# The end of a four-layer kernel: residuals off TensorE, three chunks added by GpSimd

**Trace summary.** The page is one execution under the profiler, slowest core; times in us unless marked ns, Lnnn a source line. Parts: engine busy times, 40 slices in busy tenths (PEclk is TensorE's granted clock), DMA queues, the critical chain, the costliest instruction groups (busy, mean ns, idle before and its releaser), DMA issues.

```text
span 380.2 us, 22428 instructions; the slowest of 8 cores (373.6 to 380.2 us)
## 1 busy us (share of the span) xinstructions
PE 348.9 (92%) x8918; PEld 334.6 (88%) x8918; DVE 292.6 (77%) x1660; ACT 259.9 (68%) x1229; POOL 214.1 (56%) x408
## 2 busy tenths in 40 slices
PE   0799988999999999999999899999999998959896
PEld 0587977899999999999999898899999998959785
DVE  2667687768556799876577699988788989998874
ACT  3455677757667677776577787887877776865714
POOL 2467556912541166438733596578545765994740
PEclk9999999999999999999999999999999999998899
DMA  7994311002000200010002000010001002000003
GB/s 175 314 319 133 124 50 32 4 5 45 19 4 4 60 3 3 8 57 7 3 3 61 3 4 4 6 59 4 4 3 61 4 5 47 15 29 4 2 2 111
DMA packets 6872, 17.14 MB, mean 45 GB/s; under 512 B 1776, under 2 KB 3056, under 8 KB 6768
## 3 DMA queue, kind: packets, MB, share of 16 engines
q1 hardware_dynamic: 6688, 15.70, 14.0%
q10 hardware_dynamic: 80, 0.00, 0.0%
HBM read 14.62 MB, written 1.08 MB: 41 GB/s over the span
## 4 chain that ended last, share of the span: by engine, by line
PE 71%; DVE 15%; issue 4%; ACT 4%; DMA 4%; POOL 2%; SPq 0%; DVEq 0%; POOLq 0%; ACTq 0%
PE rnn_bank L564 21%; PE hid_bank L564 20%; PE spike_bank L564 14%; PE y_bank L564 13%; DVE dve_bank L1008 3%; PE hid_bank L677 2%; DVE hid_lo L1120 2%; DMA small<-small_w 2%; DVE u_mem L1045 2%; DMA gates_all<-gates_scratch 1%; DVE minus_kept L1059 1%; DVE h_split L1054 1%; DVE spikes L1048 1%; POOL hid L1240 1%; DVE w_split L1091 1%
## 5 line engine op out<-in xcount | busy, mean ns | idle before, releaser
L564 PE MATMUL rnn_bank<-h_split,wh_split 128*128 128x40 f16 (+3 forms) x3060 | 130.4, 182 | 14.3 <-DVE h_split L1054 5.0
L564 PEld LDWEIGHTS rnn_bank<-h_split,wh_split 128*128 128x128 f16 x3060 | 109.8, 98 | 23.2 <-DVE h_split L1054 8.4
L564 PE MATMUL hid_bank<-stream_split,w_split 128*128 128x128 f16 (+1 forms) x1728 | 119.3, 214 | 4.0 <-DVE act_g L1100 4.0
L564 PEld LDWEIGHTS hid_bank<-stream_split,w_split 128*128 128x128 f16 x1728 | 92.5, 98 | 4.2 <-DVE act_g L1100 4.2
L810 ACT ACTIVATE h_split<-rnn_bank 128x8 f16<-128x8 f32 x255 | 45.0, 176 | 72.2 <-PE rnn_bank L564 69.8
L564 PE MATMUL spike_bank<-spikes,v_split 128*128 128x40 f16 (+3 forms) x2040 | 92.0, 180 | 1.2 <-DVE spikes L1048 0.9
L564 PE MATMUL y_bank<-hid_hi,w_split 128*128 128x128 f16 (+1 forms) x864 | 91.0, 214 | 1.4 <-DVE hid_lo L1120 0.8
L1045 DVE TENSOR_TENSOR u_mem<-spike_bank,minus_kept 128x8 f32<-128x8 f32 x256 | 41.7, 163 | 62.2 <-PE spike_bank L564 57.4
L1240 POOL TENSOR_TENSOR hid<-hid,gates_all 128x256 f32<-128x256 f32 (+1 forms) x72 | 58.3, 812 | 40.1 <-ACT hid L840 20.3
L1251 POOL TENSOR_TENSOR tap_sum<-tap_sum,tap_product 128x128 f32<-128x128 f32 (+2 forms) x114 | 65.5, 584 | 27.2 <-ACT tap_product L863 26.9
L564 PE MATMUL y_bank<-hid_lo,w_split 128*128 128x128 f16 (+1 forms) x432 | 74.9, 214 | 0.0
(11 more groups left out here) (144 smaller groups left out, 455.0 us busy)
## 6 DMA issues: line engine op xcount, KB each, us to landing
rows<-big_w SPq DMA_DIRECT2D x14, 512.0 KB, 8.3
gates_all<-gates_scratch SPq DMA_DIRECT2D x7, 512.0 KB, 4.3
stream<-x_t SPq DMA_DIRECT2D x1, 896.0 KB, 14.6
small<-small_w SPq DMA_DIRECT2D x1, 772.0 KB, 8.6
small<-small_w SPq DMA_DIRECT2D x1, 571.0 KB, 10.6
gates_all<-gates_scratch SPq DMA_DIRECT2D x2, 256.0 KB, 3.6
out_t<-stream SPq DMA_DIRECT2D x2, 256.0 KB, 2.7
small<-small_w SPq DMA_DIRECT2D x1, 384.0 KB, 3.6
```

Source lines behind the costliest of these rows:

```text
L564: last = nc.tensor.matmul(out, w, v, start=first and j == 0, stop=j == len(pairs) - 1, skip_group_check=True)
```

**Timings so far.**

| what | value |
|---|---|
| median of 3 executions (lowest to highest) | 380.56 us (379.91 to 381.48) |
| the profiled execution, its own time | 381.96 us |
| its span on the slowest core, core 3 | 380.2 us |
| spans of the eight cores | 373.6 to 380.2 us |
| busy in the span: PE, DVE, ACT, POOL | 92%, 77%, 68%, 56% |
| ScalarE's table load ahead of the last tanh (L883): start, length | 371.98 us, 1.28 us |
| tanh of LAST (c_t, L789): start, length | 373.28 us, 0.42 us |
| ScalarE's copies of one odd chunk (L878), two operations | 0.62 us |
| VectorE's adds of chunk 8, two operations of 64 tokens: start, length | 376.92 us, 0.48 us |
| four output stores: issue, issue to landing | 0.53 to 0.61 us, 2.3 to 2.9 us |

**Reference program.**

```python
x = x + rnn(x, cond)                    # h = tanh(x_t Wx^T + h Wh^T), 256 steps
x = x + spiking(x, cond)                # membrane u, spike = u > 1, 256 steps
x = x + moe(x, cond)                    # 2 shared and 8 routed experts, top 2
# last layer:
conv = conv_b + sum(x_pad[:, k:k + L] * taps[k] for k in range(32))
proj = conv @ Wp + bp
b_t, c_t = softplus(proj[..., :64]), tanh(proj[..., 64:])
u = x @ Ws + bs
state = decay * state + dt * b_t * u    # over 256 steps
x = x + (c_t * state) @ Wo + bo
```

**Modification.** TensorE no longer writes residuals, and the identity leaves the constants that are loaded. VectorE adds chunks 0, 1, 4, 6, 7 and 8. Chunks 2, 3 and 5 are copied by ScalarE with their bias from PSUM to SBUF buffers that are free by then, and GpSimd adds them to the stream, one operation per chunk. VectorE adds chunks 0 and 1 ahead of the chain of LAST, none inside it, and the rest behind it. ScalarE makes no copy ahead of the table load. The stores are unchanged, but they wait for GpSimd in place of ScalarE.

```diff
-    ... ("out", D), ("identity", P),
+    ... ("out", D),
-        COPIED = range(1, CHUNKS, 2)
+        COPIED = (2, 3, 5)
+        out_temp = {c: (tap_sum[0], *tap_product)[j][:, :, 0:CHUNK_TOKENS[c]] for j, c in enumerate(COPIED)}
...
             if c in COPIED:
-                engine.wait_ge(out_copied, KD * copied_before(c + 1))
+                engine.wait_ge(out_added, copied_before(c + 1))
...
-            def residual(c):
-                if c >= len(out_banks):
-                    wait_out(pe, c - len(out_banks))
-                for mt in range(KD):
-                    products(out_banks[...][:, mt, ...], [(identity, stream[:, mt, in_stream(chunk(c))])], first=mt == 0)
...
             for c in range(CHUNKS):
-                if c in COPIED:
-                    residual(c)
                 outputs(c)
...
             def copy_out(c):
                 act.wait_ge(out_sums, c + 1)
                 for kd in range(KD):
-                    nc.scalar.activation(stream[:, kd, in_stream(chunk(c))], out_banks[...], ACT.Identity, bias=...).then_inc(out_copied, 1)
+                    nc.scalar.activation(out_temp[c][:, kd, :], out_banks[...], ACT.Identity, bias=...).then_inc(out_copied, 1)
             z_copies(LAST_GROUP)
             soften(LAST, 1)
-            copy_out(COPIED[0])
             nc.scalar.preload_act_table_set("gelu_and_others")
             c_copy(LAST_GROUP)
-            for c in COPIED[1:]:
+            for c in COPIED:
                 copy_out(c)
...
             add_out(0)
-            add_out(2)
+            add_out(1)
             dve.wait_ge(soft_done, 4)
...
             scan(LAST, 1)
-            add_out(4)
             dve.wait_ge(scanned, 3)
             dve.wait_ge(post_copied, POST_COPIES * len(GROUPS))
             nc.vector.tensor_tensor(by_time(y_t, LAST), by_time(c_t, LAST), turned(state, LAST), ALU.mult).then_inc(last_read, 1)
-            for c in range(6, CHUNKS):
+            for c in range(2, CHUNKS):
                 if c not in COPIED:
                     add_out(c)
...
+            for c in COPIED:
+                at = stream[:, :, in_stream(chunk(c))]
+                pool.wait_ge(out_copied, KD * copied_before(c + 1))
+                nc.gpsimd.tensor_tensor(at, out_temp[c], at, ALU.add).then_inc(out_added, 1)
```

More of the change, by code:

```diff
@@ L83 @@
     ("cond_tok", KD * P), ("router", 2 * KD * N_ROUTED), ("router_bias", N_ROUTED), ("iota", N_ROUTED),
-    ("taps", KD * TAPS), ("proj", KD * 2 * N_STATE), ("skip", KD * N_STATE), ("out", D), ("identity", P),
+    ("taps", KD * TAPS), ("proj", KD * 2 * N_STATE), ("skip", KD * N_STATE), ("out", D),
     ("proj_bias", 1), ("skip_bias", 1), ("out_bias", KD), ("conv_bias", KD),
@@ L344, in build @@
         proj_bias, skip_bias = part("proj_bias"), part("skip_bias")
-        identity = part("identity")
         out_bias, conv_bias = part("out_bias"), part("conv_bias")
@@ L450, in build @@
         out_sums, out_done, out_stored = sem("out_sums"), sem("out_done"), sem("out_stored")
-        out_copied = sem("out_copied")
+        out_copied, out_added = sem("out_copied"), sem("out_added")
         step = lambda t: slice(B * t, B * (t + 1))
@@ L695, in project @@
                 last.then_inc(post_sums, 1)
-            def residual(c):
-                if c >= len(out_banks):
-                    wait_out(pe, c - len(out_banks))
-                for mt in range(KD):
-                    products(out_banks[c % len(out_banks)][:, mt, 0:CHUNK_TOKENS[c]], [(identity, stream[:, mt, in_stream(chunk(c))])], first=mt == 0)
             def outputs(c):
@@ L709, in outputs @@
                     pe.wait_ge(last_read, 1)
-                if c not in COPIED and c >= len(out_banks):
+                if c >= len(out_banks):
+                    assert c - len(out_banks) not in COPIED
                     wait_out(pe, c - len(out_banks))
                 for mt in range(KD):
-                    last = products(out_banks[c % len(out_banks)][:, mt, 0:CHUNK_TOKENS[c]], [(w_out_dt[:, mt * P:(mt + 1) * P], y_t[:, chunk(c)])], first=mt == 0 and c not in COPIED)
+                    last = products(out_banks[c % len(out_banks)][:, mt, 0:CHUNK_TOKENS[c]], [(w_out_dt[:, mt * P:(mt + 1) * P], y_t[:, chunk(c)])], first=mt == 0)
                 last.then_inc(out_sums, 1)
@@ L877, in copy_out @@
                 for kd in range(KD):
-                    nc.scalar.activation(stream[:, kd, in_stream(chunk(c))], out_banks[c % len(out_banks)][:, kd, 0:CHUNK_TOKENS[c]], ACT.Identity, bias=out_bias[:, kd:kd + 1]).then_inc(out_copied, 1)
+                    nc.scalar.activation(out_temp[c][:, kd, :], out_banks[c % len(out_banks)][:, kd, 0:CHUNK_TOKENS[c]], ACT.Identity, bias=out_bias[:, kd:kd + 1]).then_inc(out_copied, 1)
             z_copies(LAST_GROUP)
             soften(LAST, 1)
-            copy_out(COPIED[0])
             nc.scalar.preload_act_table_set("gelu_and_others")
             c_copy(LAST_GROUP)
-            for c in COPIED[1:]:
+            for c in COPIED:
                 copy_out(c)
@@ L1295 @@
         "taps": rows(cond.T),
-        "proj": rows(a["L3_cond_Wp"]), "skip": rows(a["L3_cond_Ws"]), "out": lay(a["L3_cond_Wo"], D), "identity": np.eye(P, dtype=np.float32),
+        "proj": rows(a["L3_cond_Wp"]), "skip": rows(a["L3_cond_Ws"]), "out": lay(a["L3_cond_Wo"], D),
         "proj_bias": column(a["L3_cond_bp"]), "skip_bias": lay(column(a["L3_cond_bs"]), 1),
```

**After the run.** Change in run time: -0.36%.

The kernel with the change took 379.03 us (median of 20 executions, 378.29 to 381.59) against 381.14 us for the kernel before, executed beside it. The ratio is 0.9964, with a 95% interval of 0.9946 to 0.9982: 1.4 us less (0.7 to 2.1), taken as a share of 380.56 us. The two medians are 2.1 us apart, which is the edge of that interval. The ratio leaves out one disturbed execution of before, at 398.56 us; the median of before holds it.

What follows compares the result with a forecast made beforehand. It took TensorE to bound the end before, and GpSimd's additions and the order of the stores after. The last store 0.75 us earlier, less some 0.1 given back, made 379.9 us, from 378.9 to 381.1.

Steps and rivals of the forecast that it cites:

- TensorE's residuals bounded the end before: Last 11 us: the chain of waits runs through TensorE up to 376.9 us, its last piece holding chunk 7's residual.
- most of the TensorE time taken away would not be collected: End of kernel: over 2 us of TensorE time saved, mostly not collected; GpSimd and the order of the stores take over.
- the smaller load of constants is worth next to nothing: Load of constants without the identity: next to no gain, as the interleaved stages of 358 us are left as they were.
- The step whose size was off: the end: Last stores: the fourth issued at 376.7 in place of 377.47 us, 0.75 us earlier, some 0.1 given back by close stores.
- each addition on GpSimd: GpSimd adding three chunks behind ScalarE's copy of chunk 2 (by 373.5): 0.85 us each, the third ending at 376.1.
- The expectation of a last store that lands only 0.1 us later than before: Behind the last issue: two stores so close together give back some 0.1 us of the 0.75 us gained.
- The rival that I named: GpSimd's additions take 1.2 us each beside VectorE, end at 377.1; last store at 377.8, kernel 380.9 us; no chance of its own.
- the rest of the expected gain: End of kernel: last store issued 0.75 us earlier, some 0.1 given back; kernel at 379.9 us, about 0.2% gained.

**Why the prediction was right, and which step of it missed.**

**What was right.** It said 379.9 us, within 0.5%, from 378.9 to 381.1, and the kernel took 379.03 us at a ratio of 0.9964. That is near the lower edge of the range: the gain, 1.4 us by the ratio, is twice the 0.65 us that were forecast, and it is inside because the range was wide, for the larger part of it comes from a source that the prediction put at nothing. It said that TensorE's residuals bounded the end before, and that most of the TensorE time taken away would not be collected, because GpSimd and the order of the stores take over. Both are borne out. With only the order of the end changed and residuals kept, the time from the first output product to the end of the span stayed at 10.86 us (10.84 before): TensorE was the limit. Without residuals it fell to 10.34 us, while TensorE was rid of four residuals of 0.84 us each (two chunks, one of them with a residual, kept it 1.72 us before, and 0.88 without).

**The step that missed: "the smaller load of constants is worth next to nothing".** By the marks in the traces it is the larger part of the gain. Taking the identity out made each row of the array of constants 15,384 bytes long instead of 15,896, and the load of the recurrent weights, issued at 1.16 us and unchanged in size, landed 1.0 us earlier. The recurrence can't start without it. The first weight load for the spiking layer, in the mean of the eight cores, moved from 17.61 to 16.74 us, and with the identity loaded again, unused, it was back at 17.66. With zeros behind the rows, which restore the old distance and aren't loaded, it stood at 18.04 us on a second chip. With the old number of bytes at the new distance it stood at 17.06 on that chip. In the prediction I argued from the stages being left as they were; but the recurrence is a chain of 256 dependent steps, and the late start was still there at the end of the spiking layer. The last step of the spiking layer was at 321.0 to 321.3 us in the five profiled kernels with the old distance and at 319.9 to 320.4 in the three with the new one (means of eight cores). The single cores say the same with more scatter: among the 64 of the eight profiles, taken within each kernel, a core whose first weight load was 1 us later had its last step 0.8 us later (95%: 0.2 to 1.4).

**The step whose size was off: the end.** I had the fourth store issued 0.75 us earlier and 0.1 of it given back. It was issued 1.0 us earlier, and 0.5 was given back. I let each addition on GpSimd take 0.85 us and put the end of the third 6.7 us behind the first output product; they took 0.73 and 0.70, and the third ended at 6.3. The third store, which needs it, started 0.1 us later, but its turn behind the second store came at the same time: the additions and the issues both ran 0.7 us apart, and the trace doesn't say which held the other stores. Both started from the first addition: chunk 2 opens the first store, its copy stood behind a table load of 1.28 us and tanh, and from there the data of the four stores ran without a gap, at 312 to 363 GB/s, for 1.05 MB. The expectation of a last store that lands only 0.1 us later than before fails when all the data go out together: the time from its issue to the end of the span was 3.25 us in place of 2.75.

**The rival that I named**, additions of 1.2 us beside VectorE, did not occur: 0.73 us, and 1.40 for two.

**The main cause of the measured outcome.** Marks in the traces, averaged over the eight cores, give two sources for the 1.4 us that the ratio shows: 0.9 to 1.0 us from an earlier start, since with its rows 512 bytes closer together in HBM the array of constants gave up the recurrent weights 1.0 us sooner, and 0.5 us at the end, from residuals taken off TensorE. Each source was undone alone, and its mark went back: the first spiking weight load with the old distance (17.66 us against 16.74, and on a second chip 18.04 against 17.06), the end with the residuals kept (10.86 us from the first output product, against 10.34). That the two add up to the ratio is arithmetic on marks of one profiled execution each. In whole times it is only in part shown: with the identity loaded again the ratio was 0.999, as the sum asks, but with the old distance alone restored it was 0.9965 (0.9935 to 0.9996), no different from the kernel with the old bytes at the new distance, 0.9965. In the mean span of the eight cores over their executions the two are 0.3 us apart (-0.2 to 0.9), while of the six kernels made to test this the two at the new distance came out 1.2 and 1.3 us below the kernel before, and the four at the old one from 0.9 below to 0.1 above. So the earlier start is shown, and that it reaches the end of the kernel is likely; that all of it does is not shown.

**Where the rest of the expected gain went.** Residuals off TensorE are worth 1.0 us when ScalarE copies one chunk ahead of its table load and VectorE adds one chunk inside the chain: that kernel took 9.86 us from the first output product to the end, against 10.84 before. The change ran the chain in one go, which starts chunks 7 and 8 sooner by 0.6 us but holds back the first store by 1.8, and so gave back half of that microsecond. Even there the second store waited for GpSimd, whose addition of chunk 3 ended 5.47 us behind the first output product. With three residuals back on TensorE and GpSimd idle, the stretch was 10.35 us: in the order of the change, GpSimd as the adder brought next to nothing over that.

**What to carry to other kernels.**

At the end of a kernel, look at when the first store can go as well as the last: where results come as fast as the stores take them, all the data go out in one run behind the first store (1.05 MB in 3.1 us here), and an order that finishes the last chunk 0.6 us sooner at the price of a first store 1.8 us later lost 0.5 us. A change that takes a column out of a packed array of constants changes the distance of its rows for every load from it, though only one of four landed differently here; check the landing of the first loads in the trace before you put a gain down to the code that was edited. Where the slowest core changes from one execution to the next, marks averaged over all cores resolve tenths of a microsecond that the ratio of times doesn't; but one profile is one execution, so hold them against the mean span of all cores over all executions.

**What the runs showed of the hardware.**

A load of 260 KB in 128 rows of 2,080 bytes landed 5.7 to 5.9 us after its issue in four kernels with rows 15,896 bytes apart, and 4.8 us in two with 15,384; on the second chip 6.2 and 5.2 (means of the eight cores). A few late rows make the difference: in the packets of the traces 112 of the 128 rows had arrived by 4.5 to 4.8 us from the start of the span in all eight kernels, and the last row at 6.6 to 6.8 us with the old distance and 5.6 with the new, 7.1 and 6.0 on the second chip. The load of 384 KB ahead of it, from the same rows, landed after 3.5 to 3.6 us at either distance (3.8 and 3.6 on the second chip), and the one of 772 KB behind it after 7.9 to 8.0 (8.3 and 8.2). Why these distances differ wasn't found: only these two were tried. In the Trainium skill, the page "DMA: Bandwidth & Descriptors", section "Latency and other measured facts", tells of row pitches of 512 KiB and more at which copies between arrays in HBM slow down, and of a padding of 4 KiB that restores them while one of 192 bytes does not. Neither of our distances is such a pitch, and here 512 bytes were enough to move a landing by 1.0 us; whether the two have a cause in common no run here shows.

The last of four stores that follow each other without a gap landed later: 3.25 us from its issue to the end of the span, 2.75 when they are spread over 5.5 us. On one core of after, on four of the kernel with the old distance restored by zeros and on one of the kernel with the old number of bytes at the new distance, it was 3.6 to 4.1 us with the last issue at the same place. In the Trainium skill, the page "DMA: Bandwidth & Descriptors", section "Anatomy of one DMA — SWDGE (gpsimd) path", puts a fixed part of about 2.0 us and the bytes at 436 GB/s on a transfer that GpSimd issues. That would be 2.45 us for 192 KB, an estimate by that page; the last store before, of 192 KB and issued by SyncE, landed in 2.3 us, near that.
